# Cross-attention kernel: keys' low halves in another order of queues, and matmuls of 512 columns for the high halves of the probabilities

## The chip, the cores and the metric

The kernel runs on one core of one Trainium2 chip. The metric is the time of one execution on the device in microseconds (us); smaller is better. The times given are medians of several executions. Beside them stands one execution that the hardware profiler recorded, with its own time.

## What is computed

Four batches of 1024 query rows and 77 context rows, width 256, 16 heads of 64:

```python
Qh = (Q @ W_Q).reshape(B, Lq, H, D_K).transpose(0, 2, 1, 3)
Kh = (K @ W_K).reshape(B, Lk, H, D_K).transpose(0, 2, 1, 3)
Vh = (V @ W_V).reshape(B, Lk, H, D_V).transpose(0, 2, 1, 3)
scores = jnp.einsum('bhqd,bhkd->bhqk', Qh, Kh) / jnp.sqrt(jnp.float32(D_K))
scores = scores + jnp.triu(jnp.full((Lq, Lk), NEG_INF), k=1)
attn = jax.nn.softmax(scores, axis=-1)
ctx = jnp.einsum('bhqk,bhkd->bhqd', attn, Vh).transpose(0, 2, 1, 3).reshape(B, Lq, H * D_V)
x = Q + ctx @ W_O
# then layer norm of x over the last axis, with ln_gamma and ln_beta
```

Q is `x` (4, 1024, 256); K and V are both `ctx_1024` (4, 77, 256). The causal mask touches only the first 128 query rows of a batch, as there are 77 keys.

## The kernel before

**Folding.** The kernel never forms queries or values per head. In the head of the program it makes, for each batch, a matrix `a` = W_Q Kh^T / 8 of 256 x 1232 (16 heads x 77 keys) and a matrix `vo` = Vh W_O of 1232 x 256 (in ten chunks of 128 rows, c = 0 to 9). After that a tile of 128 query rows needs only x a (the scores), a softmax per head, the probabilities turned so that keys lie on the partitions, and their product with vo (the mix).

**High and low halves.** Matmuls run in fp32r. For accuracy an operand is kept as two parts: HI, its value rounded by a copy to fp32r, and LO, the value less HI. A product is three matmuls: HI x HI, HI x LO and LO x HI (`PASSES`).

**Tiles and engines.** There are 32 tiles, n = 8b + t, eight in a batch. `par` is n mod 2, `half` is n div 2. The heads lie in three score banks of PSUM (s = 0, 1, 2 with 4, 6 and 6 heads: 308, 462 and 462 columns). In step n:

- TensorE (PE) does, in this order, the scores of tile n+1 in banks 0 and 1 (`scores_bank`, 6 matmuls each), the turn of tile n (`turn`, ten transposes into three `t_bank`s: chunks 0 to 3, 4 to 7, 8 and 9), the scores of bank 2, and `mix(n)`, 30 matmuls of 256 columns into `o_bank[par]`. The first bank of a turn needs the scaled probabilities of banks 0 and 1, the other two also those of bank 2.
- VectorE (DVE) takes the maxima of a score bank (`max_bank`, with the mask added first for the first tile of a batch), adds the mix of tile n-1 to the query rows (`residual`) and takes its statistics, inverts the sums (`invert_bank`), splits the x tile of n+2, and makes the low halves of the turned probabilities (`turned_lo`).
- ScalarE (ACT) does the exps head by head (`exp_bank`) and the high halves of the turned probabilities (`turned_hi`).
- GpSimd (POOL) scales the probabilities of tile n+1 (`scale_bank`), bank by bank, with the layer norm of tile n-1 (`norm`) between bank 0 and banks 1 and 2.
- SyncE (SP) issues every DMA: x tiles two to four steps ahead, residual rows behind `y_added`, outputs behind `out_ready`.

Each engine works its list in the written order; semaphores such as `scored`, `maxed`, `exped`, `inverted`, `scaled`, `turned`, `pt_hi`, `pt_lo`, `mixed` and `y_added` count what is done.

**Crossing into the next batch.** `a` has room for two batches. While batch b runs, its successor's six pieces (two chunks of 128 rows, c, by three score banks, s) are copied out of `a_all`: ACT makes the HI pieces (`a_piece_hi`), POOL the LO pieces (`a_piece_lo`), one piece behind each of six steps. The last step of a batch computes the scores of the next batch's first tile, and PE waits ahead of it for all pieces, by one count: `pe.wait_ge(a_lo, NA * (b + 1) + ND)`. After that step's mix PE transposes the next batch's `vo` (`vo_banks`, 20 transposes into five banks, g = 0 to 4); ACT makes the HI halves of banks 1 to 4 and DVE that of bank 0 and all LO halves.

**The head.** For batch 0 the pieces of banks 0 and 1 get their LO halves on DVE (count `a_lo_first`) and those of bank 2 on POOL. Scores of tile 0 follow, then `vo_banks(0)`, then the first step.

The matmuls of a mix, before:

```python
work = [(c, HI, m) for c in range(NC) for m in (HI, LO)] + [(c, LO, HI) for c in range(NC)]
for i, (c, s, m) in enumerate(work):
    if c % 4 == 0 and m == HI:
        pe.wait_ge(pt_hi if s == HI else pt_lo, NT * n + c // 4 + 1)
    last = nc.tensor.matmul(o_bank[par][:, 0:D], pt[par][:, s, c, :], vo[:, m, c, :],
                            start=(i == 0), stop=(i == len(work) - 1))
```

## Time and profile before

| | us |
|---|---|
| median of 3 executions | 319.84 |
| lowest, highest | 319.6, 320.27 |
| profiled execution, its own time | 320.87 |
| its span, first to last instruction | 319.1 |

| engine | busy, us | share | instructions |
|---|---|---|---|
| PE (matmuls) | 303.5 | 95% | 2244 |
| PEld (weight loads, beside PE) | 290.2 | 91% | 2244 |
| ACT | 248.2 | 78% | 1228 |
| DVE | 211.6 | 66% | 545 |
| POOL | 211.0 | 66% | 327 |

Line numbers (L418) are those of the kernel before: L390 the scores, L409 the turn, L418 the mix, L374 the vo transposes, L939 POOL's low pieces, L880 its scaling, L720 the residual add, L722 the statistics, L517 the HI halves of vo, L506 those of the turned probabilities, L498 the exps. A row of the timeline gives the start, the time from the first start to the last end of the instructions merged in it, engine, line, operation, the program's names and shapes and how many there are, and in brackets the idle time before it with what ended it. Matmuls overlap, so the distance of two starts tells more than the length of one. PEclk is the TensorE clock that was granted, as a share of 2.4 GHz. The windows of the rows below are cut where a mix starts (165.71, 236.28 and the ends 107.31, 177.85, 246.86) and where a pause of PE ends (101.24, 171.71, 242.28). L327 is the fold of keys and values head by head.

### The profile page before, as it was taken

What the parts mean: (1) busy time and instruction counts of PE and PEld (TensorE: products, weight loads), DVE (VectorE), ACT (ScalarE), POOL (GpSimd) and SP (SyncE); (2) the same over time, 40 slices, a digit from 0 to 9 for tenths busy, and PEclk for the clock granted to TensorE, in tenths of its full rate; (3) what the DMA queues carried; (4) which work ended last, traced back from release to release, by engine and by line L of the source; (5) the groups of instructions that cost most, each with busy time, mean ns of one, the idle gap of its engine ahead of it and who ended that gap; (6) DMA issues with size and microseconds to landing.
All of it is one profiled execution on the core that took longest, in us unless ns stands there. A gap on an engine that the chain in (4) does not pass through costs nothing.

```text
span 319.1 us, 8051 instructions
## 1 busy us (share of the span) xinstructions
PE 303.5 (95%) x2244; PEld 290.2 (91%) x2244; DVE 211.6 (66%) x545; ACT 248.2 (78%) x1228; POOL 211.0 (66%) x327
## 2 busy tenths in 40 slices
PE   7999989999996999999997999999997999999993
PEld 7999979999996999999996999999996999999993
DVE  3889887666662896666662786666664976666673
ACT  4999798888884788888884788888884787777780
POOL 1667344787886547787885557787884666666654
PEclk9999999999998999999998999999999999999998
DMA  7930001111110011111111101111111101111101
GB/s 223 345 131 4 2 0 35 51 49 49 49 50 34 18 49 51 49 49 49 49 49 35 52 14 51 49 49 49 49 49 49 51 23 62 49 49 33 35 33 35
DMA packets 18756, 17.62 MB, mean 55 GB/s; under 512 B 1840, under 2 KB 18736, under 8 KB 18736
## 3 DMA queue, kind: packets, MB, share of 16 engines
q1 hardware_dynamic: 18736, 17.36, 17.6%
q8 instruction: 11, 0.18, 0.3%
q14 instruction: 9, 0.07, 0.1%
HBM read 13.16 MB, written 4.19 MB: 54 GB/s over the span
## 4 chain that ended last, share of the span: by engine, by line
PE 80%; ACT 10%; DVE 4%; issue 2%; POOL 2%; DMA 1%; POOLq 0%; SPq 0%; DVEq 0%; ACTq 0%
PE o_bank L418 32%; PE s_bank L390 31%; PE t_bank L409 10%; ACT probs L498 6%; DVE a_all L679 2%; DMA raw_k<-in_L_xattn_W_K_dram 1%; PE t_bank L374 1%; ACT a_room L491 1%; ACT pt L506 1%; POOL a_room L939 1%; PE s_bank L298 1%; PE t_bank L327 1%; PE o_bank L374 1%; DVE neg_max L703 1%; PE t_bank L298 1%
## 5 line engine op out<-in xcount | busy, mean ns | idle before, releaser
L498 ACT ACTIVATE probs<-s_bank,neg_max 128x77 f32<-128x77 f32 x512 | 159.5, 371 | 55.3 <-DVE neg_max L703 55.1
L880 POOL TENSOR_TENSOR probs<-probs,inv_sum 128x462 f32<-128x462 f32 (+1 forms) x94 | 85.6, 923 | 72.4 <-DVE inv_sum L708 72.4
L390 PE MATMUL s_bank<-a_room,xt 128*128 128x462 f32 (+1 forms) x576 | 124.1, 361 | 7.0 <-POOL a_room L939 7.0
L498 ACT ACTIVATION_READ_ACCUMULATOR probs<-s_bank,neg_max 128x1 f32 x512 | 128.9, 252 | 0.0
L418 PEld LDWEIGHTS o_bank<-vo_room,pt 128*128 128x128 f32 x960 | 118.0, 188 | 2.4 <-DVE vo_room L636 0.9
L418 PE MATMUL o_bank<-vo_room,pt 128*128 128x256 f32 x960 | 119.2, 281 | 0.6 <-ACT pt L506 0.6
L390 PEld LDWEIGHTS s_bank<-a_room,xt 128*128 128x128 f32 x576 | 96.9, 192 | 13.6 <-POOL a_room L939 7.6
L703 DVE TENSOR_REDUCE neg_max<-s_bank 128x6 f32<-128x462 f32 (+1 forms) x96 | 55.7, 580 | 22.6 <-PE s_bank L390 22.1
L708 DVE RECIPROCAL inv_sum<-exp_sum 128x6 f32<-128x6 f32 (+1 forms) x96 | 17.6, 183 | 53.7 <-ACT probs L498 53.5
L636 DVE TENSOR_TENSOR pt<-t_bank,pt 128x512 fp32r<-128x512 f32 (+1 forms) x96 | 51.6, 592 | 0.3 <-ACT pt L506 0.3
L506 ACT ACTIVATE pt<-t_bank 128x512 fp32r<-128x512 f32 (+1 forms) x96 | 44.0, 544 | 1.9 <-PE t_bank L409 1.7
L409 PE MATMUL t_bank<-ident,probs 128*128 128x128 f32 x320 | 41.4, 276 | 0.7 <-POOL probs L880 0.5
L409 PEld LDWEIGHTS t_bank<-ident,probs 128*128 128x128 f32 x320 | 37.6, 143 | 4.2 <-POOL probs L880 0.8
L903 POOL TENSOR_TENSOR o_tile<-zg,beta 128x256 f32<-128x256 f32 x31 | 23.0, 740 | 3.8 <-POOL zg L900 2.4
L900 POOL TENSOR_TENSOR zg<-z,gamma 128x256 f32<-128x256 f32 x31 | 22.7, 733 | 2.6
L898 POOL TENSOR_SCALAR z<-y,neg_mean,rstd 128x256 f32<-128x256 f32 x31 | 17.2, 554 | 5.5 <-POOL rstd L888 5.5
L939 POOL TENSOR_TENSOR a_room<-a_all,a_room (+1 forms) x20 | 20.0, 1002 | 0.0
L888 POOL TENSOR_TENSOR rstd<-var_eps,minus_half 128x1 f32<-128x1 f32 x32 | 17.7, 553 | 2.5
L720 DVE TENSOR_TENSOR y<-o_bank,x_res 128x256 f32<-128x256 f32 x32 | 13.3, 416 | 5.3 <-PE o_bank L418 5.3
L700 DVE TENSOR_TENSOR s_bank<-s_bank,mask 128x462 f32<-128x462 f32 (+1 forms) x12 | 7.1, 589 | 13.0 <-PE s_bank L390 13.0
L491 ACT ACTIVATE a_room<-a_all (+2 forms) x24 | 15.1, 656 | 0.0
L722 DVE BATCH_NORM_STATS2 bn_raw<-y 128x6 f32<-128x256 f32 x32 | 13.7, 428 | 1.1
(95 smaller groups left out, 246.5 us busy)
## 6 DMA issues: line engine op xcount, KB each, us to landing
xt_raw<-in_x_t_dram SPq DMA_DIRECT2D x32, 128.0 KB, 2.0
x_res<-in_x_dram SPq DMA_DIRECT2D x32, 128.0 KB, 2.0
out_dram<-o_tile SPq DMA_DIRECT2D x32, 128.0 KB, 1.7
raw_k<-in_L_xattn_W_K_dram SPq DMA_DIRECT2D x4, 256.0 KB, 4.6
raw_q<-in_W_Q_t_dram SPq DMA_DIRECT2D x4, 256.0 KB, 5.9
raw_v<-in_L_xattn_W_V_dram SPq DMA_DIRECT2D x4, 256.0 KB, 6.4
raw_o<-in_L_xattn_W_O_dram SPq DMA_DIRECT2D x4, 256.0 KB, 7.4
ctx_raw<-in_ctx_t_dram SPq DMA_DIRECT2D x1, 308.0 KB, 4.1
```

What stands on the lines that cost most here:

```text
L390: last = nc.tensor.matmul(s_bank[s][:, 0:hi - lo], xt[par][:, st, c, :], a_rows[:, bass.ds(a_slot(b, mv) * ND + c, 1), lo:hi].rearrange("p ...
L409: last = nc.tensor.transpose(t_bank[j][:, i * P:(i + 1) * P], key_chunk(probs[par], c), ident[:])
L418: last = nc.tensor.matmul(o_bank[par][:, 0:D], pt[par][:, s, c, :], vo[:, m, c, :], start=(i == 0), stop=(i == len(work) - 1))
L491: nc.scalar.activation(a_piece(b, HI, c, s), a_raw_piece(b, c, s), ACT.Copy).then_inc(a_hi, 1)
L498: last = nc.scalar.activation(probs[par][:, h * LK:(h + 1) * LK], s_bank[s][:, (h - h0) * LK:(h - h0 + 1) * LK], ACT.Exp, bias=neg_max[:, ...
L506: nc.scalar.activation(dst, t_bank[j][:, 0:T_CHUNKS[j] * P], ACT.Copy).then_inc(pt_hi, 1)
L636: return nc.vector.tensor_tensor(out_lo, value, hi.bitcast(F32), ALU.subtract)
L703: nc.vector.tensor_reduce(neg_max[:, par, h0:h1], view, AX.X, ALU.max, negate=True).then_inc(maxed, 1)
L880: nc.gpsimd.tensor_tensor(view, view, inv_sum[:, par, h0:h1].unsqueeze(2).to_broadcast([P, h1 - h0, LK]), ALU.mult).then_inc(scaled, 1)
L900: nc.gpsimd.tensor_tensor(zg[:], z[:], gamma[:], ALU.mult).then_inc(ln_zg, 1)
L903: nc.gpsimd.tensor_tensor(o_tile[par][:], zg[:], beta[:], ALU.add).then_inc(out_ready, 1)
L939: nc.gpsimd.tensor_tensor(a_piece(b, LO, c, s), a_raw_piece(b, c, s), a_piece(b, HI, c, s).bitcast(F32), ALU.subtract).then_inc(a_lo, 1)
```

## The change

Three things are edited.

1. The keys' pieces. ACT and POOL have two pieces behind the first step of a batch and one behind each of the next four, so that the last one comes one step sooner. For batch 0 all LO pieces are made by POOL, between its other halves, and counted by `a_lo` alone; ACT's order in the head changes with them.
2. The mix. `vo` is laid out with a chunk's HI and LO halves side by side, and the HI half of a chunk of probabilities meets both in one matmul of 512 columns. The output bank then holds two partial sums of 256 columns, and `residual` adds both, with a new semaphore `y_first` between the two adds. The LO half meets HI values in matmuls of 256 columns as before.
3. The first step of the program gets an order of its own on PE (`first_step`) and ACT; DVE makes both halves of vo banks 0 and 1 there. The wait for the last vo low half moves into the mix. `mask` gets another place in memory.

The core of the diff:

```diff
@@ -92,7 +92,8 @@
         a_rows = a_room[:, :].rearrange("p (w n) -> p w n", n=HK)
-        vo = vo_room[:, :].rearrange("p (s c n) -> p s c n", s=2, c=NC)
+        vo = vo_room[:, :].rearrange("p (c s n) -> p s c n", s=2, c=NC)
+        vo_wide = vo_room[:, :].rearrange("p (c n) -> p c n", c=NC)
         wk = a_room[:, 0:W_PARTS].rearrange("p (s c n) -> p s c n", s=2, c=ND)
@@ -111,6 +112,7 @@
         vo_all = over("vo_all", [P, B * ND, (NJ + 1) * PW], "vo_pair")
+        mask = sb("mask", [P, LK], F32)
         room_base["pt0"] = next_address()
@@ -157,7 +158,7 @@
-        a_hi, a_lo, a_lo_first = sem("a_hi"), sem("a_lo"), sem("a_lo_first")
+        a_hi, a_lo = sem("a_hi"), sem("a_lo")
         vo_made, vo_hi, vo_hi_dve, vo_lo = (sem(n) for n in ("vo_made", "vo_hi", "vo_hi_dve", "vo_lo"))
@@ -165,7 +166,7 @@
         turned, pt_hi, pt_lo, mixed = sem("turned"), sem("pt_hi"), sem("pt_lo"), sem("mixed")
-        y_added, bn_done, stats_done = sem("y_added"), sem("bn_done"), sem("stats_done")
+        y_first, y_added, bn_done, stats_done = sem("y_first"), sem("y_added"), sem("bn_done"), sem("stats_done")
         ln_small, ln_rstd, ln_z, ln_zg, out_ready = (sem(n) for n in ("ln_small", "ln_rstd", "ln_z", "ln_zg", "out_ready"))
@@ -378,10 +379,7 @@
                 if first:
-                    if s < 2:
-                        pe.wait_ge(a_lo_first, ND * (s + 1))
-                    else:
-                        pe.wait_ge(a_lo, ND)
+                    pe.wait_ge(a_lo, ND * (s + 1))
                     w_stored_wait(NF - len(ring) + S_RING[s])
@@ -392,9 +390,9 @@
-            def turn(n, par, after_vo=None, very_last=False):
-                for j in range(NT):
+            def turn(n, par, banks=range(NT), after_vo=None, very_last=False):
+                for j in banks:
                     if very_last:
@@ -409,14 +407,17 @@
-            def mix(n, par):
-                work = [(c, HI, m) for c in range(NC) for m in (HI, LO)] + [(c, LO, HI) for c in range(NC)]
-                for i, (c, s, m) in enumerate(work):
-                    if c % 4 == 0 and m == HI:
-                        pe.wait_ge(pt_hi if s == HI else pt_lo, NT * n + c // 4 + 1)
-                    last = nc.tensor.matmul(o_bank[par][:, 0:D], pt[par][:, s, c, :], vo[:, m, c, :],
-                                            start=(i == 0), stop=(i == len(work) - 1))
+            def mix(n, par, after_vo=None):
+                for s, done in ((HI, pt_hi), (LO, pt_lo)):
+                    wide = 2 * D if s == HI else D
+                    for c in range(NC):
+                        if c % 4 == 0:
+                            pe.wait_ge(done, NT * n + c // 4 + 1)
+                        if after_vo is not None and s == HI and c in (0, 2 * (NV - 1)):
+                            pe.wait_ge(vo_lo, after_vo + (NV if c else NV - 1))
+                        last = nc.tensor.matmul(o_bank[par][:, 0:wide], pt[par][:, s, c, :], vo_wide[:, c, 0:wide],
+                                                start=(s == HI and c == 0), stop=(s == LO and c == NC - 1))
                 last.then_inc(mixed, 1)
@@ -426,20 +427,31 @@
                     scores_bank(n + 1, 1 - par, 1, b)
-                turn(n, par, after_vo, very_last=not with_scores)
+                turn(n, par, after_vo=after_vo, very_last=not with_scores)
                 if with_scores:
                     scores_bank(n + 1, 1 - par, 2, b)
-                if after_vo is not None:
-                    pe.wait_ge(vo_lo, after_vo + NV)
-                mix(n, par)
+                mix(n, par, after_vo)
+            def first_step():
+                pe.wait_ge(xt_lo, 2)
+                scores_bank(1, 1, 0, 0)
+                scores_bank(1, 1, 1, 0)
+                turn(0, 0, banks=range(1), after_vo=0)
+                scores_bank(1, 1, 2, 0)
+                turn(0, 0, banks=range(1, NT), after_vo=0)
+                mix(0, 0, after_vo=0)
             def batch(b, last):
-                step(4 * b, 0, b, after_vo=NV * b)
+                if b == 0:
+                    first_step()
+                else:
+                    step(4 * b, 0, b, after_vo=NV * b)
                 with pe.Fori(0, 3) as i:
...
                 if not last:
-                    pe.wait_ge(a_lo, NA * (b + 1) + ND)
+                    pe.wait_ge(a_lo, NA * (b + 2))
                 step(4 * b + 3, 1, b + 1, with_scores=not last)
@@ -499,8 +511,8 @@
-            def turned_hi(n, par):
-                for j in range(NT):
+            def turned_hi(n, par, banks=range(NT)):
+                for j in banks:
                     act.wait_ge(turned, NT * n + j + 1)
@@ -514,30 +526,33 @@
                 act.wait_ge(vo_made, NV * b + g + 1)
-                nc.scalar.activation(vo[:, HI, 2 * g:2 * g + 2, :].rearrange("p c n -> p (c n)"), vo_bank[g][:],
+                nc.scalar.activation(vo[:, HI, 2 * g:2 * g + 2, :], vo_bank[g][:].rearrange("p (c n) -> p c n", c=2),
                                      ACT.Copy).then_inc(vo_hi, 1)
...
-                step(T * b, 0)
-                with act.Fori(0, 3 if last else 2) as i:
-                    step(T * b + 2 * i + 1, 1)
-                    if not last:
-                        a_piece_hi(b + 1, i, 0)
-                    step(T * b + 2 * i + 2, 0)
-                    if not last:
-                        a_piece_hi(b + 1, i, 1)
                 if last:
+                    with act.Fori(0, 3) as i:
+                        step(T * b + 2 * i + 1, 1)
+                        step(T * b + 2 * i + 2, 0)
                     turned_hi(T * b + T - 1, 1)
                     return
-                step(T * b + T - 3, 1)
+                step(T * b + 1, 1)
+                a_piece_hi(b + 1, 0, 0)
+                a_piece_hi(b + 1, 1, 0)
+                step(T * b + 2, 0)
+                a_piece_hi(b + 1, 0, 1)
+                step(T * b + 3, 1)
+                a_piece_hi(b + 1, 1, 1)
+                step(T * b + 4, 0)
                 a_piece_hi(b + 1, 0, 2)
-                step(T * b + T - 2, 0)
+                step(T * b + 5, 1)
                 a_piece_hi(b + 1, 1, 2)
-                step(T * b + T - 1, 1)
+                step(T * b + 6, 0)
+                step(T * b + 7, 1)
                 for g in range(1, NV):
                     vo_bank_hi(b + 1, g)
+                step(T * (b + 1), 0)
@@ -599,29 +614,37 @@
             values_hi(0)
-            a_pieces_hi(1)
             values_hi(1)
...
             values_hi(2)
-            a_pieces_hi(2)
+            wo_hi_quarter(0)
             values_hi(3)
-            wo_hi_quarter(0)
+            a_pieces_hi(1)
             values_hi(4)
...
             values_hi(7)
+            w_stores(0)
             wo_hi_quarter(2)
-            w_stores(0)
             w_stores(1)
+            w_stores(2)
             wo_hi_quarter(3)
-            for j in range(2, NJ):
+            w_stores(3)
+            w_stores(4)
+            a_pieces_hi(2)
+            for j in range(5, NJ):
                 w_stores(j)
-            exp_bank(0, 0, 0)
-            exp_bank(0, 0, 1)
-            exp_bank(0, 0, 2)
-            for g in range(1, NV):
-                vo_bank_hi(0, g)
+            for s in range(NS):
+                exp_bank(0, 0, s)
+            vo_bank_hi(0, 2)
+            vo_bank_hi(0, 3)
+            turned_hi(0, 0, range(1))
+            vo_bank_hi(0, 4)
+            exp_bank(1, 1, 0)
+            turned_hi(0, 0, range(1, NT))
+            exp_bank(1, 1, 1)
+            exp_bank(1, 1, 2)
             with act.Fori(0, B - 1) as b:
@@ -686,11 +709,6 @@
-            def a_piece_lo(b, c, s, done):
-                dve.wait_ge(a_hi, NA * b + done)
-                minus_hi(a_piece(b, LO, c, s), a_raw_piece(b, c, s), a_piece(b, HI, c, s)).then_inc(a_lo_first, 1)
             def max_bank(n, par, s, b=None):
@@ -717,7 +735,9 @@
                 dve.wait_ge(mixed, n + 1)
-                nc.vector.tensor_tensor(y[par][:], o_bank[par][:, 0:D], x_res[par][:], ALU.add).then_inc(y_added, 1)
+                nc.vector.tensor_tensor(y[par][:], o_bank[par][:, 0:D], x_res[par][:], ALU.add).then_inc(y_first, 1)
+                dve.wait_ge(y_first, n + 1)
+                nc.vector.tensor_tensor(y[par][:], o_bank[par][:, D:2 * D], y[par][:], ALU.add).then_inc(y_added, 1)
                 dve.wait_ge(y_added, n + 1)
@@ -747,19 +767,22 @@
-            def vo_first_bank(b):
-                dve.wait_ge(vo_made, NV * b + 1)
-                nc.vector.tensor_copy(vo[:, HI, 0:2, :].rearrange("p c n -> p (c n)"), t_bank[0][:]).then_inc(vo_hi_dve, 1)
-                vo_bank_lo(b, 0)
+            def vo_bank_both(b, g, hi_before):
+                dve.wait_ge(vo_made, NV * b + g + 1)
+                nc.vector.tensor_copy(vo[:, HI, 2 * g:2 * g + 2, :],
+                                      vo_bank[g][:].rearrange("p (c n) -> p c n", c=2)).then_inc(vo_hi_dve, 1)
+                dve.wait_ge(vo_hi_dve, hi_before + 1)
+                vo_low(g)
             def vo_bank_lo(b, g):
-                if g == 0:
-                    dve.wait_ge(vo_hi_dve, b + 1)
-                else:
-                    dve.wait_ge(vo_hi, (NV - 1) * b + g)
-                part = [vo[:, s, 2 * g:2 * g + 2, :].rearrange("p c n -> p (c n)") for s in (HI, LO)]
-                minus_hi(part[LO], vo_bank[g][:], part[HI]).then_inc(vo_lo, 1)
+                dve.wait_ge(vo_hi, (NV - 1) * b + g - 1)
+                vo_low(g)
+            def vo_low(g):
+                part = [vo[:, s, 2 * g:2 * g + 2, :] for s in (HI, LO)]
+                minus_hi(part[LO], vo_bank[g][:].rearrange("p (c n) -> p c n", c=2), part[HI]).then_inc(vo_lo, 1)
@@ -813,7 +836,7 @@
                     residual(T * b + T - 1, 4 * b + 3, 1)
-                    vo_first_bank(b + 1)
+                    vo_bank_both(b + 1, 0, b + 2)
@@ -824,20 +847,13 @@
-            def a_pieces_lo(s):
-                for c in range(ND):
-                    a_piece_lo(0, c, s, ND * s + c + 1)
             def w_stores(j):
...
                 a_stores(j)
-            a_pieces_lo(0)
-            values_lo(0)
-            a_pieces_lo(1)
-            for j in range(1, NJ):
+            for j in range(NJ):
                 values_lo(j)
@@ -846,10 +862,10 @@
             invert_bank(0, 0, 0)
-            vo_first_bank(0)
+            vo_bank_both(0, 0, 0)
             invert_bank(0, 0, 1)
+            vo_bank_both(0, 1, 1)
             invert_bank(0, 0, 2)
-            vo_bank_lo(0, 1)
             vo_bank_lo(0, 2)
@@ -921,41 +937,52 @@
-            for q in range(4):
+            def a_piece_lo(b, c, s, done):
+                pool.wait_ge(a_hi, NA * b + done)
+                nc.gpsimd.tensor_tensor(a_piece(b, LO, c, s), a_raw_piece(b, c, s), a_piece(b, HI, c, s).bitcast(F32),
+                                        ALU.subtract).then_inc(a_lo, 1)
+            def a_pieces_lo(s):
+                for c in range(ND):
+                    a_piece_lo(0, c, s, ND * s + c + 1)
+            def wv_lo_quarter(q):
                 cols = slice(q * D, (q + 1) * D)
...
                                         ALU.subtract).then_inc(wv_lo, 1)
-                if q == 1:
-                    x_lo(0)
-                    x_lo(1)
+            wv_lo_quarter(0)
+            wv_lo_quarter(1)
+            x_lo(0)
+            x_lo(1)
+            wv_lo_quarter(2)
+            a_pieces_lo(0)
+            wv_lo_quarter(3)
             for q in range(4):
...
                                         ALU.subtract).then_inc(wo_lo, 1)
-            def a_piece_lo(b, c, s, done):
-                pool.wait_ge(a_hi, NA * b + done)
-                nc.gpsimd.tensor_tensor(a_piece(b, LO, c, s), a_raw_piece(b, c, s), a_piece(b, HI, c, s).bitcast(F32),
-                                        ALU.subtract).then_inc(a_lo, 1)
-            for c in range(ND):
-                a_piece_lo(0, c, 2, 2 * ND + c + 1)
+            a_pieces_lo(1)
+            a_pieces_lo(2)
             for par in range(2):
...
             with pool.Fori(0, B - 1) as b:
-                with pool.Fori(0, 2) as i:
-                    step(4 * b + i, 1)
-                    a_piece_lo(b + 1, i, 0, 2 * i + 1)
-                    step(4 * b + i + 1, 0)
-                    a_piece_lo(b + 1, i, 1, 2 * i + 2)
+                step(4 * b, 1)
+                a_piece_lo(b + 1, 0, 0, 1)
+                a_piece_lo(b + 1, 1, 0, 2)
+                step(4 * b + 1, 0)
+                a_piece_lo(b + 1, 0, 1, 3)
+                step(4 * b + 1, 1)
+                a_piece_lo(b + 1, 1, 1, 4)
+                step(4 * b + 2, 0)
+                a_piece_lo(b + 1, 0, 2, 5)
                 step(4 * b + 2, 1)
-                a_piece_lo(b + 1, 0, 2, 5)
+                a_piece_lo(b + 1, 1, 2, 6)
                 step(4 * b + 3, 0)
-                a_piece_lo(b + 1, 1, 2, 6)
                 step(4 * b + 3, 1)
...
             with pool.Fori(HALVES - 4, HALVES - 2) as half:
```

## Rows read from the trace of the kernel before

**Rows 1.** The page's chain that ended last, by engine.

```profile
PE 80%; ACT 10%; DVE 4%; issue 2%; POOL 2%; DMA 1%; POOLq 0%; SPq 0%; DVEq 0%; ACTq 0%
```

**Rows 2.** Timeline of PE, two mixes in the middle of batch 1.

```profile
141.61 3.72 PE L418 MATMUL o_bank<-vo_room,pt 128*128 128x256 f32 x30
145.17 2.28 PE L390 MATMUL s_bank<-a_room,xt 128*128 128x308 f32 x12
...
149.64 0.64 PE L418 MATMUL o_bank<-vo_room,pt 128*128 128x256 f32 x4
```

**Rows 3.** Timeline of PE in short windows: scores of banks 0 and 1.

```profile
121.07 2.28 PE L390 MATMUL s_bank<-a_room,xt 128*128 128x308 f32 x12
...
121.92 1.43 PE L390 MATMUL s_bank<-a_room,xt 128*128 128x462 f32 x6
123.19 0.27 PE L409 MATMUL t_bank<-ident,probs 128*128 128x128 f32 x1
```

**Rows 4.** Timeline of PE at the first crossing, and the list of waits.

```profile
95.11 3.72 PE L418 MATMUL o_bank<-vo_room,pt 128*128 128x256 f32 x30
101.24 3.88 PE L390 MATMUL s_bank<-a_room,xt 128*128 128x308 f32 x12 [2.41 <-POOL a_room L939]
...
PE s_bank L390 <- POOL a_room L939: 7.0, 3, 2.4
```

**Rows 5.** Windows: length; busy us (instructions) of PE, PEld, DVE, ACT, POOL; PEclk, DMA, GB/s.

```profile
101.24:107.31 6.07, 6.07 (x28) 5.63 (x29) 3.84 (x11) 3.06 (x14) 0.41 (x1) 0.73 0.09 22
165.71:171.71 6.00, 3.72 (x32) 3.51 (x30) 1.66 (x5) 3.83 (x23) 5.53 (x8) 1.00 0.13 44
171.71:177.85 6.14, 6.14 (x28) 5.63 (x29) 4.50 (x12) 3.19 (x14) 1.05 (x3) 0.72 0.08 21
236.28:242.28 6.00, 3.72 (x32) 3.51 (x30) 1.67 (x5) 3.83 (x23) 5.53 (x8) 1.00 0.14 44
242.28:246.86 4.58, 4.58 (x28) 4.27 (x29) 3.31 (x10) 2.38 (x11) 0.00 (x0) 1.00 0.10 29
```

**Rows 6.** Timeline of POOL in the last two steps of batch 0.

```profile
92.01 1.07 POOL L939 TENSOR_TENSOR a_room<-a_all,a_room  x1
94.02 0.98 POOL L880 TENSOR_TENSOR probs<-probs,inv_sum 128x308 f32<-128x308 f32 x1 [0.95 <-DVE inv_sum L708]
...
100.08 1.11 POOL L939 TENSOR_TENSOR a_room<-a_all,a_room  x1
```

**Rows 7.** Timelines of DVE, POOL and PE in one step of batch 1.

```profile
130.55 0.42 DVE L720 TENSOR_TENSOR y<-o_bank,x_res 128x256 f32<-128x256 f32 x1
...
128.64 1.88 POOL L880 TENSOR_TENSOR probs<-probs,inv_sum 128x462 f32<-128x462 f32 x2
...
131.22 1.25 PE L409 MATMUL t_bank<-ident,probs 128*128 128x128 f32 x10
```

**Rows 8.** The same of POOL and PE, the step after the first crossing.

```profile
121.18 1.88 POOL L880 TENSOR_TENSOR probs<-probs,inv_sum 128x462 f32<-128x462 f32 x2
...
123.19 1.25 PE L409 MATMUL t_bank<-ident,probs 128*128 128x128 f32 x10
```

**Rows 9.** Timelines of ACT and PE in the head.

```profile
42.46 1.15 ACT L517 ACTIVATE vo_room<-t_bank 128x512 fp32r<-128x512 f32 x2
...
46.08 1.37 ACT L506 ACTIVATE pt<-t_bank 128x512 fp32r<-128x512 f32 x3
...
28.01 0.69 PE L327 MATMUL s_bank<-vo_pairs 64*128 64x308 f32 x6 [0.40 <-POOL vo_pairs L934]
...
46.83 3.81 PE L418 MATMUL o_bank<-vo_room,pt 128*128 128x256 f32 x30 [0.58 <-ACT pt L506]
...
54.94 1.23 PE L418 MATMUL o_bank<-vo_room,pt 128*128 128x256 f32 x9
```

**Rows 10.** Timeline of DVE after the last mix.

```profile
314.15 0.42 DVE L720 TENSOR_TENSOR y<-o_bank,x_res 128x256 f32<-128x256 f32 x1 [2.06 <-PE o_bank L418]
314.61 0.43 DVE L722 BATCH_NORM_STATS2 bn_raw<-y 128x6 f32<-128x256 f32 x1
```

1 line of the change is left out of this document (removed).

## The prediction

> **What bounds the kernel now.** I read the page's chain first: TensorE carries 80% of it, ScalarE 10% [rows 1]. What makes PE shorter shortens the time, and work added elsewhere costs only where it makes PE wait. The PE timeline comes next. In the middle of a batch one step (one tile of 128 query rows) lasts 149.64 - 141.61 = 8.03 us from mix to mix, and nothing stands between the groups: 30 mix matmuls take 145.17 - 141.61 = 3.56 us, 119 ns each [rows 2]. Then the list of waits: PE waits only for POOL's L939, three times, 7.0 us [rows 4]. That is the last step of batches 0, 1 and 2, where the scores of the next batch's first tile need all low halves of its folded keys. Three more places matter: the head (up to the first mix), POOL's margin before each turn, and the tail.
>
> **The change, part by part.**
>
> *Keys' low halves earlier.* Mix to mix, the three crossings last 107.31 - 95.11 = 12.20, 177.85 - 165.71 = 12.14 and 246.86 - 236.28 = 10.58 us [rows 4, 5]. Less 8.03 each, they cost 4.17 + 4.11 + 2.55 = 10.83 us. About 2.5 us of each is PE idle: a mix of 3.56 us from 95.11 ends at 98.67, and the scores begin at 101.24. The rest is the clock. After the first two pauses the granted clock averages 0.73 and 0.72, part of that stretch being at 1.2 GHz, while after the third it is 1.00 [rows 5]; the difference of the crossings, 1.6 us each, is its price. What is late is one instruction, the last of six low pieces, done by POOL at 100.08 + 1.11 = 101.19 [rows 6]. The change issues six pieces after five POOL steps where there were six: the last takes the place of the one at 92.01, done at about 93.1, and PE wants it at 98.67. 5.6 us of margin: the wait goes, and with it the clock's fall. ScalarE's high pieces move up alike. -10.8 us.
>
> What is late next? POOL has one step with two pieces, 2.2 us. POOL's spare time in a step is the piece, 1.07, and 0.95 of idle [rows 6], 2.0 us, so the next scaling starts 0.2 us later. That is priced together with the next item.
>
> *The second add on DVE.* The output bank now holds two partial sums, so residual() adds twice. Such an add takes 0.42 us [rows 7], and add to next instruction is 314.61 - 314.15 = 0.46 us [rows 10]. It stands ahead of max_bank 1, the statistics, the reciprocal of bank 0 and turned_lo. Behind the reciprocal waits POOL's whole list (scale 0, the norm, scale 1, scale 2), and behind scale 2 PE's turns of banks 1 and 2. POOL ends scale 2 at 128.64 + 1.88 = 130.52, the turn starts at 131.22, and its second bank, four transposes later (about 0.1 us each, ten from there in 1.25), at 131.66; its weights are loaded some 0.2 us ahead [rows 7]. Margin 0.9 us: 0.46 for the add leaves 0.45, with two pieces 0.2. The load of the next residual rows and the stores of outputs, which SP issues behind y_added and out_ready, move by the same 0.46 us and have a step of 8 us as cover. In the middle of a batch it costs nothing; were the margin gone, each 0.1 us would cost 0.1 us in each of some 28 steps.
>
> After a crossing the margin is smaller. DVE there does mask, residual and the new vo tile in one queue; scale 2 ends at 121.18 + 1.88 = 123.06, and the turn starts at 123.19, its second bank's weights near 123.45 [rows 8]. 0.4 us of margin against 0.46 of add and a mix that is 0.05 shorter: 0.1 to 0.2 us of stall, three times. +0.5 us (ends: 0 and 3 x 0.5 = +1.5).
>
> *Matmuls of 512 columns.* Per step 20 matmuls of 256 columns become 10 of 512; ten of 256 stay. The trace has no 512-column matmul. It has start to start 142 ns for 308 columns ((121.92 - 121.07)/6) and 211 ns for 462 ((123.19 - 121.92)/6) [rows 3], and 119 for 256 [rows 2]. That is one line: 0.45 ns a column and 4 to 5 ns besides; at 512 it gives 233 ns. A pair of 256 costs 238. So 5 ns x 10 x 32 tiles = -1.6 us. Ends: 238 (no gain, 0) and 211, as no 512 can be quicker than a 462 (27 x 320 = -8.6 us). I take 233, since the line holds at three widths. Fewer weight loads give nothing of their own: they lie beside the matmuls.
>
> The Trainium skill, "TensorE: Matmul & The Clock Gate", section "Back-to-back issue gap", has a warm gap of N/2.4 + 2.5 ns. For 256 columns that is an estimate of 109 where the trace has 119, and for 462 it is 195 where the trace has 211 [rows 2, 3], so the trace does not agree. At 512 it would be 216 ns and the sum some 5.5 us lower.
>
> *Head.* All low pieces of batch 0 go to POOL, in another order, vo tile 1 goes to DVE whole, and first_step() interleaves turns and scores. Before, ScalarE converts four vo tiles from 42.46, then exps of tile 1, then the three pt copies from 46.08, and PE waits 0.58 us for the first of these; mix 0 starts at 46.83 [rows 9]. Mix 0 will start 2 us earlier, as the pt copies no longer stand behind the exps. But tile 1 then waits for ScalarE, whose list up to its last exp is the same less one vo copy (1.15/2 = 0.57) and 0.3 of idle; 0.4 us more comes from the fold of the values, whose first matmuls waited 0.40 us for POOL's first piece of W_O [rows 9]; that piece now comes sooner. So mix 1 moves from 54.94 [rows 9] to about 53.7: -1.2 us (ends: 0 if POOL's four further pieces, about 4 us, are late for the first scores, and -2.1).
>
> *Tail.* After the last mix nothing hides the second add: +0.46. The exps of the last tile start some 0.2 later, because max_bank 2 does. +0.65 us (ends +0.4, +1.0).
>
> *At nothing*: mask's new address and vo's new layout (as many elements per instruction, the innermost run 256). Cover gone, a slower write of 10 vo halves per batch would cost under 1 us.
>
> **Sum**: -10.8 + 0.5 - 1.6 - 1.2 + 0.65 = -12.45 us. The profiled execution took 320.87 us (span 319.1 and 1.8 around it), so 308.4. The median, 319.84, is 1.0 lower; perhaps it has fewer spells at 1.2 GHz, then there is less to gain there. Between 319.84 - 12.45 = 307.4 and 308.4 I take 307.8 us.
>
> **Rivals.**
>
> *The second add turns into a wait in every step.* For it: all of DVE's later work and POOL's list move by 0.46 us of a 0.9 us margin, and POOL is the slowest to follow. Against it: 0.45 is left. If 0.1 us is short in some 28 steps, +2.8: 310.6 us. Chance 0.13.
>
> *The wide matmul is spaced like a 462.* For it: no row of this form exists, and why the line lies above one column per 2.4 GHz clock is not seen. At 211 ns, 8.6 in place of 1.6: 300.8 us. Against it: three widths on one line. Chance 0.07. The Trainium skill's rule above leads to this side too, by its 216 ns an estimate of 302.4 us.
>
> *The crossings give only half.* The pieces come early, but something behind them (mask, vo tiles, DVE) holds the first turns of the new batch by 1 to 2 us, and the clock falls anyway once: 313 us. Against it: in the third crossing, at full clock, the step after it lasts just 8.03 and the 2.1 us of vo transposes. Chance 0.07.
>
> *Slower: the 512-column matmul costs more than its columns*, filling a whole PSUM bank where before half a bank was written. The rest of the sum is -10.8 - 1.2 + 0.5 + 0.65 = -10.85 us, 34 ns on each of 320, so it decides from 238 + 34 = 272 ns; at 290 ns the loss is 52 x 320 = 16.6 us, the sum +5.8, the time 326 us. Against it: 462 columns, nine tenths of a bank, are on the line. Chance 0.03.
>
> *The change does not take the wait away*: PE still stops at each crossing, for another of the counts in that wait: 318 to 320 us. Against it: the list of waits names nothing but L939 there. Chance 0.02.
>
> **How the numbers follow.** The forecast has 0.68, its own range 306 to 309.5. The range runs from 304.5 (half way to the quick matmul, and a full head gain) to 311.5, which holds the first rival. A measurement of this kernel can tell some 0.2% (0.6 us) from no change. Faster 0.95, same 0.01, slower 0.04.
>
> **What would show it.** L418 as 320 matmuls of 512 columns at 233 ns start to start and 320 fewer matmuls and weight loads; no PE wait for L939 and a granted clock of 1.00 through the crossings; mix to mix 7.98 us in a batch and about 8.0 at a crossing; a second add of 0.42 us into y for each tile; mix 1 near 53.7; scale 2 ending about 0.4 us before the second bank's weights. I am wrong if the turn (L409) shows a wait for POOL in each step, or the 512 form is spaced off 233.

## The result and the profile after

| | before | after |
|---|---|---|
| median of 4 executions on one chip, us | 319.72 | 306.47 |
| lowest, highest | 319.47, 320.27 | 306.05, 307.19 |
| profiled execution, own time | 320.87 | 306.46 |
| its span | 319.1 | 304.5 |

The ratio after to before is 0.9586, 95% interval 0.9563 to 0.9608. The forecast was 307.8 us, the range 304.5 to 311.5.

The page of the kernel after: busy time of each engine with its instructions, and the engines' shares of the chain that ended last, to be read beside [rows 1]. Lines have moved: the mix is L419 (was L418), the scores L388 (L390), the turn L407 (L409), POOL's pieces L942 (L939) and scaling L896 (L880), the adds L738 and L740 (L720).

```profile
PE 296.4 (97%) x1924; PEld 270.4 (89%) x1924; DVE 218.6 (72%) x574; ACT 249.2 (82%) x1227; POOL 215.4 (71%) x331
...
PE 91%; ACT 3%; DVE 2%; issue 1%; POOL 1%; POOLq 0%; DVEq 0%
```

PE's share of the chain rises from 80% to 91%: what held PE up is gone. 320 of its matmuls and weight loads are gone too. The first crossing in the timeline of PE, beside [rows 4]:

```profile
93.21 3.63 PE L419 MATMUL o_bank<-vo_room,pt 128*128 128x512 f32 x20
96.68 2.29 PE L388 MATMUL s_bank<-a_room,xt 128*128 128x308 f32 x12
...
101.16 3.59 PE L419 MATMUL o_bank<-vo_room,pt 128*128 128x512 f32 x20
```

No bracket with an idle time stands behind the scores at 96.68, where before PE idled 2.41 us. Windows over the whole of three stretches (same columns as [rows 5]): the first crossing, the step with the vo transposes behind it, and the step after that; then the second crossing.

```profile
93.21:101.16 7.95, 7.95 (x50) 7.22 (x48) 5.24 (x14) 5.87 (x33) 4.88 (x9) 1.00 0.16 45
101.16:111.22 10.06, 10.06 (x69) 9.31 (x68) 9.92 (x27) 7.97 (x39) 5.61 (x9) 1.00 0.14 43
111.22:119.37 8.15, 8.15 (x49) 7.19 (x49) 6.22 (x17) 7.32 (x41) 6.35 (x10) 1.00 0.17 52
158.89:166.83 7.94, 7.94 (x49) 7.22 (x48) 5.23 (x14) 5.86 (x33) 4.87 (x9) 1.00 0.14 46
```

The crossings last as long as any other step (the third 7.95 us), PE is busy from end to end of them, and the granted clock is 1.00 (full speed, 2.4 GHz) where it was 0.73 and 0.72 after two of the pauses. Steps from mix to mix, in the middle of a batch:

```profile
127.25 3.63 PE L419 MATMUL o_bank<-vo_room,pt 128*128 128x512 f32 x20
130.72 2.29 PE L388 MATMUL s_bank<-a_room,xt 128*128 128x308 f32 x12
...
135.19 3.59 PE L419 MATMUL o_bank<-vo_room,pt 128*128 128x512 f32 x20
138.62 2.27 PE L388 MATMUL s_bank<-a_room,xt 128*128 128x308 f32 x12
```

135.19 - 127.25 = 7.94 us, and the steps beside it last 7.88: they alternate, on the mean 7.91 where the forecast had 7.98 and the kernel before 8.03. The mixes last 3.47 and 3.43 us to the next scores, where they lasted 3.56 [rows 2]. Start to start over all steps, a matmul of 512 columns takes 229 ns (median) and one of 256 about 115.5 (mean; the median is 114), where it took 119.

The two profiled executions, piece by piece:

| stretch | before | after | difference | forecast |
|---|---|---|---|---|
| start of mix 1 | 54.94 | 53.70 | -1.2 | -1.2 |
| three crossings | 34.92 | 23.83 | -11.1 | -10.8, and -0.15 for the mix |
| three steps with vo transposes | 30.63 | 30.21 | -0.4 | -0.15 |
| the three steps after those | 24.09 | 24.39 | +0.3 | +0.5 - 0.15 |
| 20 other steps | 160.7 | 158.1 | -2.5 | -1.0 |
| start of mix 30 to the end | 13.80 | 14.20 | +0.4 | +0.65 - 0.1 |
| sum, from unrounded starts (spans 319.1 and 304.5) | | | -14.6 | -12.45 |

The executions' own times differ by 14.4 us. The start of mix 1 is a less firm row than the others, as the part on the head below shows.

Two questions come out of this. Why is a step 0.12 us shorter and not 0.05? And do the other rows hold for the reasons given?

### The profile page after: what moved, and what is told of

It is laid out like the page before. It is cut to its first block, busy times and chain, and to the rows that moved or that the text cites. A ratio compares the mean times of both kernels' runs of the same rounds, so it can differ in the third digit from the quotient of the medians.

```text
span 304.5 us, 7366 instructions
## 1 busy us (share of the span) xinstructions
PE 296.4 (97%) x1924; PEld 270.4 (89%) x1924; DVE 218.6 (72%) x574; ACT 249.2 (82%) x1227; POOL 215.4 (71%) x331
## 4 chain that ended last, share of the span: by engine, by line
PE 91%; ACT 3%; DVE 2%; issue 1%; POOL 1%; POOLq 0%; DVEq 0%
PE o_bank L419 35%; PE s_bank L388 33%; PE t_bank L407 11%; PE s_bank L299 2%; PE t_bank L299 2%; PE s_bank L305 1%; PE t_bank L328 1%; PE t_bank L375 1%; ACT probs L510 1%; PE o_bank L299 1%; ACT vo_all L494 1%; PE s_bank L328 1%; PE o_bank L375 1%; DVE neg_max L721 1%; PE o_bank L328 1%
## 5 line engine op out<-in xcount | busy, mean ns | idle before, releaser
L896 POOL TENSOR_TENSOR probs<-probs,inv_sum 128x462 f32<-128x462 f32 (+1 forms) x94 | 85.6, 923 | 54.5 <-DVE inv_sum L726 54.5
L388 PE MATMUL s_bank<-a_room,xt 128*128 128x462 f32 (+1 forms) x576 | 121.1, 355 | 0.0
L510 ACT ACTIVATION_READ_ACCUMULATOR probs<-s_bank,neg_max 128x1 f32 x512 | 116.9, 228 | 0.0
L419 PE MATMUL o_bank<-vo_room,pt 128*128 128x256 f32 (+1 forms) x640 | 115.9, 335 | 0.1
L419 PEld LDWEIGHTS o_bank<-vo_room,pt 128*128 128x128 f32 x640 | 101.3, 188 | 15.0 <-ACT pt L518 0.5
L388 PEld LDWEIGHTS s_bank<-a_room,xt 128*128 128x128 f32 x576 | 94.7, 189 | 5.8 <-issue 0.2
L407 PE MATMUL t_bank<-ident,probs 128*128 128x128 f32 x320 | 41.4, 273 | 0.8 <-POOL probs L896 0.4
L407 PEld LDWEIGHTS t_bank<-ident,probs 128*128 128x128 f32 x320 | 36.9, 140 | 4.9 <-issue 1.9
L942 POOL TENSOR_TENSOR a_room<-a_all,a_room (+2 forms) x24 | 23.6, 996 | 0.0
L738 DVE TENSOR_TENSOR y<-o_bank,x_res 128x256 f32<-128x256 f32 x32 | 13.3, 416 | 1.5 <-PE o_bank L419 1.5
L740 DVE TENSOR_TENSOR y<-o_bank,y 128x256 f32<-128x256 f32 x32 | 13.6, 425 | 1.1
L503 ACT ACTIVATE a_room<-a_all (+2 forms) x24 | 13.1, 590 | 0.0
```

The lines of the kernel that those rows point to most:

```text
L388: last = nc.tensor.matmul(s_bank[s][:, 0:hi - lo], xt[par][:, st, c, :], a_rows[:, bass.ds(a_slot(b, mv) * ND + c, 1), lo:hi].rearrange("p ...
L407: last = nc.tensor.transpose(t_bank[j][:, i * P:(i + 1) * P], key_chunk(probs[par], c), ident[:])
L419: last = nc.tensor.matmul(o_bank[par][:, 0:wide], pt[par][:, s, c, :], vo_wide[:, c, 0:wide], start=(s == HI and c == 0), stop=(s == LO an ...
L510: last = nc.scalar.activation(probs[par][:, h * LK:(h + 1) * LK], s_bank[s][:, (h - h0) * LK:(h - h0 + 1) * LK], ACT.Exp, bias=neg_max[:, ...
L896: nc.gpsimd.tensor_tensor(view, view, inv_sum[:, par, h0:h1].unsqueeze(2).to_broadcast([P, h1 - h0, LK]), ALU.mult).then_inc(scaled, 1)
L942: nc.gpsimd.tensor_tensor(a_piece(b, LO, c, s), a_raw_piece(b, c, s), a_piece(b, HI, c, s).bitcast(F32), ALU.subtract).then_inc(a_lo, 1)
```

## The experiments

Each was profiled once. Those with a ratio were also timed in turn with the kernel before, on the same chip; the medians of before were 320.44 beside kernels 1 to 4, 320.70 beside 5, 6, 8 and 9, and 319.66 beside 7, 10, 11 and 12. Kernels 5, 6 and 7 have the one profiled execution only. The four groups (after and its before among them) were run on different occasions, and the medians of before alone lie up to 1 us apart, so differences of some 0.5 us between medians of different groups are not resolved; steps read from the traces are much finer.

**1. Only the pieces.** Before, with the new order of the keys' pieces on ACT and POOL inside the loops and nothing else:

```diff
-                    step(4 * b + i, 1)
-                    a_piece_lo(b + 1, i, 0, 2 * i + 1)
...
+                step(4 * b, 1)
+                a_piece_lo(b + 1, 0, 0, 1)
+                a_piece_lo(b + 1, 1, 0, 2)
```

> The kernel before with one part of the change alone: the six key pieces behind five steps on ScalarE and GpSimd, the last one a step sooner. If the crossings were late through that one piece and through the clock after the pause (the prediction), each crossing falls to 8.0 us mix to mix, the granted clock stays at 1.00 through them, the step after stays at 10.2, and the kernel is 10.8 us faster in a profiled run, 9.5 to 10.8 in the medians. If something else holds the crossing too (the half-gain rival), it is 4 to 7 us faster and PE shows another wait at the crossing.

309.77 us, ratio 0.9676 (0.9636 to 0.9715). Timeline of PE at the first crossing:

```profile
94.95 3.72 PE L418 MATMUL o_bank<-vo_room,pt 128*128 128x256 f32 x30
...
102.99 3.72 PE L418 MATMUL o_bank<-vo_room,pt 128*128 128x256 f32 x30
```

The window over it, in the columns of [rows 5]:

```profile
94.95:102.99 8.04, 8.04 (x60) 7.72 (x58) 5.12 (x15) 5.79 (x33) 4.60 (x8) 1.00 0.17 49
```

102.99 - 94.95 = 8.04 us, without a pause and at the full clock. The profiled execution fell from 320.87 to 310.02 us, by 10.85, and the medians by 10.67; the term was 10.8. Three quarters of the gain of the profiled execution (four fifths in the medians) are this order alone, and nothing else holds the crossing.

**2. Only the wide mix.** Before, with vo's new layout, the matmuls of 512 and the second add; old order of pieces, old head, mask where it was.

```diff
+                for s, done in ((HI, pt_hi), (LO, pt_lo)):
+                    wide = 2 * D if s == HI else D
...
+                nc.vector.tensor_tensor(y[par][:], o_bank[par][:, D:2 * D], y[par][:], ALU.add).then_inc(y_added, 1)
```

> The kernel before with the other part alone: chunks of values with their halves side by side, matmuls of 512 columns, two adds. Theory A (the steps' gain comes from the matmuls): steps in a batch of 7.91 us (8.03 before), 30 x 0.12 = -3.6; the tail +0.4; and the three crossings get longer by about 0.4 each, since the second add delays GpSimd's list and with it the late piece: about -2.0 us in all, and PE's wait for L939 grows from 7.0 to about 8.5. Theory B (the gain of the steps beyond 5 ns a pair comes from the moved mask, that is, from addresses): steps of 7.98, in all -0.0 to -0.5 us.

320.77 us, ratio 1.0023 (1.0002 to 1.0044): no gain, and 0.3 us more than before on the medians. The steps are those of theory B. Timeline of PE at the first crossing, and PE's wait there:

```profile
94.86 3.67 PE L420 MATMUL o_bank<-vo_room,pt 128*128 128x512 f32 x20
101.29 3.00 PE L391 MATMUL s_bank<-a_room,xt 128*128 128x308 f32 x12 [2.76 <-POOL a_room L943]
...
PE s_bank L391 <- POOL a_room L943: 8.2, 3, 2.8
```

A mix lasts 3.51 us and a step 7.98, as forecast for the matmuls. But POOL's list is 0.4 us late through the second add, and where PE waits for POOL the wait grows: 8.2 us in all against 7.0 [rows 4]. With 0.4 in the tail and 0.1 after each crossing, this takes back the 1.6 us. The pauses of PE are 2.7 to 2.8 us long here. In the profiled execution the granted clock fell after the first of them only (0.72 over the 6.2 us behind it), where it fell after two of the shorter pauses of before. So a pause of this length brings the slow clock at times and not always. The wide mix pays only because the pieces left the critical path.

**3. The mask's place.** After, with the line `mask = sb(...)` back in its old place, so that `pt`, the turned probabilities (the mix's weights), and what follows lie 320 bytes lower in each partition, as before.

> The changed kernel with the mask tile at its old place, so that the turned probabilities, x tiles and probabilities lie at their old addresses. Theory B (addresses): the 256-column matmuls go back from 115.5 to 118.5 ns start to start and the 512s from 229 to 233, steps of 7.98, +2.1 us. Theory A: nothing moves by more than 0.3 us, and the steps stay at 7.88 and 7.94.

308.33 us, ratio 0.9632 (0.9590 to 0.9673), 1.9 us more than after on the medians and 1.5 by the ratios, whose intervals just overlap. The traces tell it better: from mix 1 to mix 31 it is 243.3 us here and 241.5 in after, 1.75 us apart. Timeline of PE in mid-batch:

```profile
127.86 3.67 PE L419 MATMUL o_bank<-vo_room,pt 128*128 128x512 f32 x20
...
135.84 3.67 PE L419 MATMUL o_bank<-vo_room,pt 128*128 128x512 f32 x20
```

7.98 us, every time; 512 columns at 232 ns and 256 at 119. That is the forecast to the hundredth. The other 0.07 us of each step hang on an address.

**4. Narrow again.** After, with pairs of 256 into one sum and one add.

```diff
+                        for m in range(wide // D):
+                            last = nc.tensor.matmul(o_bank[par][:, 0:D], pt[par][:, s, c, :], vo[:, m, c, :],
...
-                nc.vector.tensor_tensor(y[par][:], o_bank[par][:, D:2 * D], y[par][:], ALU.add).then_inc(y_added, 1)
```

> The changed kernel with each 512-column matmul again as two of 256 into the same 256 columns, and one add; layout and order stay. If merging itself saves (237 - 229 = 8 ns a pair), the steps grow by 0.08 us (+2.5 us), while the tail gives back 0.4 and the steps after the crossings 0.2 each: about +1.5 us. If the new layout of the values already makes each 256-column matmul quicker (115.5 ns instead of 118.5), a pair costs 231 and the steps grow by 0.02 only: -0.4 us or so, and the wide matmuls would be worth nothing by themselves.

308.26 us, ratio 0.9628 (0.9590 to 0.9673). Timeline of PE:

```profile
128.29 3.70 PE L420 MATMUL o_bank<-vo_room,pt 128*128 128x256 f32 x30
131.83 2.28 PE L388 MATMUL s_bank<-a_room,xt 128*128 128x308 f32 x12
...
136.29 3.70 PE L420 MATMUL o_bank<-vo_room,pt 128*128 128x256 f32 x30
```

8.00 us a step at the new address, against 8.03 at the old. So a step costs 8.03 (narrow, old address), 7.98 (wide, old), 7.99 (narrow, new) and 7.91 (wide, new): the two gains are 0.05 and 0.04 alone and 0.12 together. The mix itself, from its start to the next scores, takes 3.56 us (narrow, old), 3.51 (wide, old), 3.54 (narrow, new; the rows show 131.83 - 128.29) and 3.45 (wide, new). So the new address gives a narrow mix only 0.02 us and a wide one 0.06. A matmul of 256 columns takes 118.4 ns here, on the mean, against 118.7 in before: its 115.5 ns in after are seen only where wide and narrow matmuls share the mix. That also answers the rival of this run: the new layout of the values does not quicken the 256s. With the address in place, merging is worth 0.08 us a step, or 1.8 us on the medians after the second add is paid, against the 1.5 forecast for this run. Kernels 1 to 4 do not separate the new layout of `vo` from the new address in the narrow case.

**5 to 7. Which object, and how far.** Mask in its old place each time, with unused bytes put in elsewhere: 64 ahead of `pt`, 320 between `pt` and `xt`, 128 ahead of `pt`.

```diff
-        mask = sb("mask", [P, LK], F32)
+        pad = sb("pad", [P, 16], F32)
```

> The changed kernel with the mask at its old place and an unused tile of 64 bytes a partition ahead of the turned probabilities, so that these, the x tiles and the probabilities move by 64 bytes instead of 320. If any move off the old addresses quickens the mix, the steps are 7.88 to 7.94 us, the 512s 229 ns and the low-half 256s 113 to 117 ns start to start. If it takes just the distance of 320 bytes, they stay at 7.98, 232 and 119 as with the mask back.

> The same with 320 unused bytes between the turned probabilities and the x tiles: the mix's weights stay at their old addresses, while x tiles and probabilities lie where the changed kernel has them. If the addresses of the mix's own weights matter, the mix is as with the mask back (232 and 119 ns) and only the scores keep their small gain; if it is the others' addresses (what ScalarE, VectorE and GpSimd read and write beside the mix), the mix is as in the changed kernel (229 and 113 to 117).

> The changed kernel with the mask at its old place and 128 unused bytes ahead of the turned probabilities. If it is the place within 128 bytes that counts (old start 165120, a multiple of 128; with 64 or 320 more it is 64 off), the mix is slow again: steps 7.98, 232 and 119 ns. If any distance from the old place does it, the steps are 7.88 and 7.94.

The profiled executions took 306.86, 308.57 and 307.56 us. Timelines of PE, first with 64 bytes ahead:

```profile
127.76 3.63 PE L420 MATMUL o_bank<-vo_room,pt 128*128 128x512 f32 x20
...
135.71 3.59 PE L420 MATMUL o_bank<-vo_room,pt 128*128 128x512 f32 x20
```

with 320 bytes behind `pt`:

```profile
128.31 3.67 PE L420 MATMUL o_bank<-vo_room,pt 128*128 128x512 f32 x20
...
136.29 3.66 PE L420 MATMUL o_bank<-vo_room,pt 128*128 128x512 f32 x20
```

and with 128 bytes ahead:

```profile
127.54 3.67 PE L420 MATMUL o_bank<-vo_room,pt 128*128 128x512 f32 x20
...
135.52 3.63 PE L420 MATMUL o_bank<-vo_room,pt 128*128 128x512 f32 x20
143.45 0.85 PE L420 MATMUL o_bank<-vo_room,pt 128*128 128x512 f32 x3
```

64 bytes give all of what 320 give: steps of 7.88 and 7.94. The same shift behind `pt`, which moves `xt` and the probabilities but not `pt`, gives nothing: 7.98. That kernel and after differ in the place of `pt` and of the mask alone, and the kernel with 64 bytes is quick with the mask in its old place. So it is the place of `pt`. 128 bytes give a part: steps of 7.93 to 7.99, 7.95 on the mean, with 512 columns at 227 ns (median; mean 230) but 256 at 119 to 120. The two theories had named 7.98 and 7.88 to 7.94, so neither holds as stated, and the rule of the address stays open. Each of the three is a single execution, but the steps repeat within it some 20 times.

**8 and 9. How much DVE may do.** After, with the first residual add done twice (8) and three times (9); the result is the same, the path longer.

```diff
+                nc.vector.tensor_tensor(y[par][:], o_bank[par][:, 0:D], x_res[par][:], ALU.add).then_inc(y_first, 1)
+                dve.wait_ge(y_first, 2 * n + 2)
```

> The changed kernel with the first residual add done twice (same result): 0.46 us more on VectorE in each tile, ahead of the maximum of bank 1. By the margin read from the trace (GpSimd's second scaling ends 0.53 us before the second turn bank's weights in mid-batch), the steps stay at 7.88 to 7.94 or grow by less than 0.1, while the step after a crossing, already short of margin, grows by 0.4 and the tail by 0.46: +2 to +4 us in all. If the margin were not there (the rival of a wait in each step), each step would grow by 0.46: +14 us.

> The changed kernel with the first residual add done three times: 0.92 us more in each tile. The margin of 0.53 is then short by 0.4: steps of about 8.3 us and a wait of the turn for GpSimd in each, +12 to +15 us in all. If the chain is looser than I read it (maximum of bank 1 and the exps run beside it), the steps grow by less than 0.2.

310.50 us, ratio 0.9696 (0.9644 to 0.9748), and 321.05 us, 1.0010 (0.9998 to 1.0023). With one add more, mid-batch steps of batches 1 and 2 last 7.87 to 8.00, but some of the first and the last batch 8.08 to 8.26; over the 20 other steps it is 0.05 on the mean, 1.1 us in all. The rest of the 3.9 us on the span is 0.64 in each pair of crossing and vo step, where PE now waits for `y` (0.26 at its weight loads) and for ScalarE's turned halves (0.24), 0.13 in each step after it where 0.4 was forecast, 0.5 in the tail and 0.1 in the head. With two more the turn waits in mid-batch. Timeline of PE and PE's waits, kernel 9:

```profile
139.66 3.59 PE L419 MATMUL o_bank<-vo_room,pt 128*128 128x512 f32 x20
...
145.32 0.65 PE L407 MATMUL t_bank<-ident,probs 128*128 128x128 f32 x4
146.22 0.87 PE L407 MATMUL t_bank<-ident,probs 128*128 128x128 f32 x6 [0.25 <-POOL probs L900]
...
148.18 3.63 PE L419 MATMUL o_bank<-vo_room,pt 128*128 128x512 f32 x20
...
PE t_bank L407 <- POOL probs L900: 3.4, 14, 0.4
```

148.18 - 139.66 = 8.52 us for this step and 8.05 for the next, 8.31 on the mean of the 20 steps, as forecast; 14.6 us on the span in all. The ten transposes fall apart into four and six just where the turn's second bank needs scale 2. So the margin is real and about 0.5 us: one add more uses it up, and the next costs 0.35 of its 0.45 us in each step. Why the cost falls on every second step is open.

**10. The stall after a crossing.** After, with the low half of vo bank 4 made by DVE behind the x split of a batch's first step instead of ahead of it.

```diff
-                    for g in range(NT, NV):
-                        vo_bank_lo(vo_b, g)
+                    vo_bank_lo(vo_b, NT)
+                if first:
+                    vo_bank_lo(vo_b, NT + 1)
```

> The changed kernel with one edit on VectorE: in the first step of a batch the low half of vo bank 4 is made behind the split of the x tile instead of ahead of the maximum of bank 1; PE needs it only at the mix's chunk 8. If the step after a crossing is longer (8.13 for 7.91 us) because VectorE's queue delays the first reciprocal and with it GpSimd's list, it falls to 7.9, three times: -0.6 us. If GpSimd is held by something else there, nothing moves.

306.43 us, ratio 0.9580 (0.9552 to 0.9609). Timeline of PE, the step that lasted 8.15:

```profile
111.31 3.64 PE L419 MATMUL o_bank<-vo_room,pt 128*128 128x512 f32 x20
...
116.89 1.26 PE L407 MATMUL t_bank<-ident,probs 128*128 128x128 f32 x10
...
119.25 3.64 PE L419 MATMUL o_bank<-vo_room,pt 128*128 128x512 f32 x20
```

Now 7.94 us, and the turn takes 1.26, not 1.46. The three stalls of 0.2 are gone, so DVE's queue had caused them. But in the head PE now waits 0.70 us for POOL's probabilities where it waited 0.41, and from the first scores to mix 1 it takes 19.32 us against 19.01 of after, which takes back half. The profiled span is 0.4 us shorter than that of after, and the medians differ by 0.04 us, less than can be resolved.

**11. The last tile narrow.** Kernel 10, with the narrow mix and one add for tile 31 alone.

```diff
+                        if very_last:
+                            for m in range(wide // D):
+                                last = nc.tensor.matmul(o_bank[par][:, 0:D], pt[par][:, s, c, :], vo[:, m, c, :],
```

> The kernel f2_vo_low_late, and for the last tile alone the mix again as 30 matmuls of 256 columns into one sum with one add. The tail loses the second add, 0.46, and gains 10 x 8 ns = 0.08: -0.4 us against f2_vo_low_late, -1.0 against the changed kernel. If the tail's term of the prediction is wrong, no difference.

306.33 us, ratio 0.9577 (0.9550 to 0.9605), span 303.9. Timeline of DVE in the tail:

```profile
299.03 0.42 DVE L744 TENSOR_TENSOR y<-o_bank,x_res 128x256 f32<-128x256 f32 x1 [1.58 <-PE o_bank L421]
299.49 0.43 DVE L750 BATCH_NORM_STATS2 bn_raw<-y 128x6 f32<-128x256 f32 x1
```

The statistics follow the first add at once; the last mix to the end takes 8.84 us against 9.24, the 0.4 forecast. The profiled execution is the shortest of all, but the median is only 0.14 us below that of after, where 1.0 was forecast, and not told apart from it.

**12. A plain first step.** After, with the ordinary step for tile 0 on PE and ACT.

```diff
-                if b == 0:
-                    first_step()
-                else:
-                    step(4 * b, 0, b, after_vo=NV * b)
+                step(4 * b, 0, b, after_vo=NV * b)
```

> The changed kernel with the first step of the program in the order of every other first step, on PE and on ScalarE. As predicted: mix 0 starts 1.5 to 2 us later (near 46.4), mix 1 only 0.8 to 1.1 later, since ScalarE's list sets it, and the kernel is about 1 us slower. Rival: the head's gain comes from the fold of the values alone (0.4), and this is within 0.2 us of the changed kernel.

306.30 us, ratio 0.9571 (0.9538 to 0.9603): no slower than after, where 1 us slower was forecast. Timeline of PE in the head, first of after:

```profile
34.69 3.64 PE L388 MATMUL s_bank<-a_room,xt 128*128 128x308 f32 x18
...
44.74 4.02 PE L419 MATMUL o_bank<-vo_room,pt 128*128 128x512 f32 x20
...
51.72 0.87 PE L407 MATMUL t_bank<-ident,probs 128*128 128x128 f32 x6 [0.41 <-POOL probs L896]
...
53.70 3.59 PE L419 MATMUL o_bank<-vo_room,pt 128*128 128x512 f32 x20
```

and of kernel 12:

```profile
34.97 3.65 PE L388 MATMUL s_bank<-a_room,xt 128*128 128x308 f32 x18
...
46.05 3.76 PE L419 MATMUL o_bank<-vo_room,pt 128*128 128x512 f32 x20
...
54.12 3.59 PE L419 MATMUL o_bank<-vo_room,pt 128*128 128x512 f32 x20
```

`first_step` starts mix 0 by 1.3 us sooner and loses nearly all of it ahead of mix 1, where POOL's probabilities are late. From the first scores to mix 1 it is 19.01 us with it and 19.15 without, so it is worth 0.14 us; the rival came out nearer than the forecast.

## Why the prediction was right and where it was wrong

**Crossings: mechanism and size right.** Kernel 1 measures the term alone: -10.85 for -10.8. In the kernel after POOL ends its last piece well ahead (timeline of POOL at the first crossing, then, in batch 1, the step with two pieces):

```profile
90.65 1.12 POOL L942 TENSOR_TENSOR a_room<-a_all,a_room  x1
...
124.64 1.53 POOL L942 TENSOR_TENSOR a_room<-a_all,a_room  x2
126.53 0.86 POOL L896 TENSOR_TENSOR probs<-probs,inv_sum 128x308 f32<-128x308 f32 x1 [0.35 <-DVE inv_sum L726]
```

It is done at 91.77 and wanted at 96.68, a margin of 4.9 us where 5.6 was worked out. One detail was off: the step with two pieces was priced at 2.2 us of pieces and 0.2 us of delay. The two it holds are of 308 columns and take 1.53 together, and POOL still waits 0.35 us behind them. The row used [rows 6] was one of a 462-column piece.

**Second add: right in mid-batch and after a crossing.** Timelines of POOL, PE and DVE in one step of batch 1:

```profile
130.66 1.88 POOL L896 TENSOR_TENSOR probs<-probs,inv_sum 128x462 f32<-128x462 f32 x2
...
132.84 1.25 PE L407 MATMUL t_bank<-ident,probs 128*128 128x128 f32 x10
...
132.16 0.41 DVE L738 TENSOR_TENSOR y<-o_bank,x_res 128x256 f32<-128x256 f32 x1
132.61 0.42 DVE L740 TENSOR_TENSOR y<-o_bank,y 128x256 f32<-128x256 f32 x1
```

The second add follows 0.45 us behind the first (0.46 forecast). Scale 2 ends at 132.54, the second bank's weights load about 0.23 us behind the turn's start, at some 133.07: 0.53 us of margin where 0.45 was forecast. Kernels 8 and 9 show where it ends, so the rival with a wait in every step was half a microsecond away. It did not come. After a crossing the stall came as forecast, at its upper end: 8.13 - 7.91 = 0.2 us each. Timelines there of POOL and of PE's weight loads:

```profile
115.39 1.88 POOL L896 TENSOR_TENSOR probs<-probs,inv_sum 128x462 f32<-128x462 f32 x2
...
116.60 0.57 PEld L407 LDWEIGHTS t_bank<-ident,probs 128*128 128x128 f32 x4
117.39 0.64 PEld L407 LDWEIGHTS t_bank<-ident,probs 128*128 128x128 f32 x6 [0.22 <-issue]
```

Scale 2 ends at 117.27, and the fifth weight load comes at 117.39. The profile names this wait "issue"; the gap between four and six loads gives it away. Kernel 10 took it away.

**Matmuls of 512 columns: the term that was mis-sized.** -1.6 us was forecast and some 0.12 x 30 = -3.6 came. The pitch itself was right at the old address: 232 ns for 233, steps of 7.98 (kernels 2 and 3). In the kernel after it is 229, and the prediction had named a pitch off 233 as a sign of being wrong. The step that failed is "At nothing: mask's new address". With the wide mix in place the address is worth 1.5 to 1.9 us (kernel 3 against after): it moves `pt`, and with it the pitch of both forms, 232 to 229 and 119 to 115.5 ns. No reason had been given for putting it at nothing.

The formula of the Trainium skill, "TensorE: Matmul & The Clock Gate", section "Back-to-back issue gap", which the prediction used, gives an estimate of 216 ns for 512 columns; the page has it for a matmul by itself. The runs have 227 to 232, so the trace does not agree with it here either. The term was priced per change of code; what the wide mix is worth also depends on the rest, as kernel 2 shows: without the pieces' new order it brings nothing.

**Head: size right in part by luck, cause partly wrong.** Mix 0 was forecast 2 us sooner and came 2.1 sooner; mix 1 was forecast at 53.7 and came at 53.70. But `first_step`, to which the prediction gave the early mix 0, has hardly a share in what is left at mix 1. From the first scores to mix 1 it was 19.86 us before (35.08 to 54.94), is 19.15 in kernel 12 and 19.01 in after; the first scores themselves begin 0.39 us sooner (34.69). Of the 0.85 us, 0.7 come from the new order without `first_step` (the sum had 0.57 for ACT's missing copy and 0.3 for its idle time), and 0.1 from `first_step`. This length is firm: in eight kernels with the head of after it is 18.97 to 19.01 us. The 0.4 us of the earlier scores is not. The wait of 0.40 us for POOL's piece of W_O is gone, as the sum had it, but the first scores begin anywhere from 34.46 to 35.25 us in the eleven traces with POOL's new order in the head, and from 34.92 to 35.15 in the three without. Mix 1 starts between 53.70 and 54.23 in them, and after has the earliest, so the exact agreement with 53.7 is in part luck.

**Tail.** +0.4 for +0.65: the add is there, as in [rows 10] with one row more. Timeline of DVE after the last mix:

```profile
299.09 0.42 DVE L738 TENSOR_TENSOR y<-o_bank,x_res 128x256 f32<-128x256 f32 x1 [1.51 <-PE o_bank L419]
299.55 0.42 DVE L740 TENSOR_TENSOR y<-o_bank,y 128x256 f32<-128x256 f32 x1
```

**From the profile to the median.** The profiled execution of before was 1.15 us above its median, that of after equals it. The profiled times differ by 14.4 us, the medians by 13.25. That fits the guess that the medians of before have fewer spells at 1.2 GHz: executions of before with a mean clock of 0.995 had spans near 317.6, those with 0.985 or 0.986 of 318.0 to 319.4. Without the address, the forecast of 307.8 would have stood against about 308.3 (kernel 3).
